# FFN0's last two sums formed token-major, and the work between FFN0 and attention 1 spread over both stages

## The diff under test

FFN0's last two sums (the second round) are formed with tokens on the partitions: each step's down product is four blocks of 128 rows by 256 features, with g as the stationary operand. The residual enters as matmuls with the identity at the first step of a sum, and the two biases as matmuls at its last. The sum of rows 0 to 511 is ready eight steps before the end; its norms, transposes, the projections of k, of both q blocks and the values are placed beside the last eight steps. The sum of rows 512 to 1023 is kept after the last step, and its norms, transposes and projections are placed in attention 1: in its lead-in and at fixed positions of its ring. Some buffers have other addresses, the second load of q and k is issued at unit 5 in place of 0, and the early loads and splits of FFN1's first experts come one or two units later.

```diff
+    MID = 3 * N0 + ULAG
+
+    def tokens5(i):
+
+        return PS[:, 5 + i // 2, D * (i % 2):D * (i % 2) + D]
+
+    class Mid:
+
+
+
+        kept = sem("mid_kept")
+        stat, step = sem("mid_stats"), sem("mid_power")
+        scaled, x, y = sem("mid_scaled"), sem("mid_x"), sem("mid_normal")
+        ft, fhi, flo = sem("mid_turned"), sem("mid_hi"), sem("mid_lo")
+
+        @staticmethod
+        def keep(act, hf):
+            act.wait_ge(s_dn, N0 * (3 + hf))
+            for j in range(2):
+                act.activation(y_h[hf][:, 2 * j:2 * j + 2, :], PS[:, 5 + j, :].rearrange("p (t d) -> p t d", d=D), ACT.Copy)\
+                   .then_inc(Mid.kept, 1)
+
+        @staticmethod
+        def moments(dve, hf, second):
+            at = 16 * hf + 8 * second
+            for i in range(4):
+                if second:
+                    dve.wait_ge(Mid.x, 4 * hf + i + 1)
+                else:
+                    dve.wait_ge(Mid.kept, 2 * hf + i // 2 + 1)
+                dve.bn_stats(stats[:, i, :], x_res[:, 4 * hf + i, :] if second else y_h[hf][:, i, :]).then_inc(Mid.stat, 1)
+            dve.wait_ge(Mid.stat, at + 4)
+            for i in range(4):
+                dve.bn_aggr(mv[:, i, :], stats[:, i, :]).then_inc(Mid.stat, 1)
+
+        @staticmethod
+        def power(pool, hf, second):
+            at = 6 * hf + 4 * second
+            pool.wait_ge(Mid.stat, 16 * hf + 8 * second + 8)
+            pool.tensor_scalar(rstd[:, 0:4], mv[:, 0:4, 1], EPS, None, ALU.add).then_inc(Mid.step, 1)
+            pool.wait_ge(Mid.step, at + 1)
+            pool.tensor_tensor(rstd[:, 0:4], rstd[:, 0:4], mhalf[:, 0:4], ALU.pow).then_inc(Mid.step, 1)
+            if not second:
+                pool.tensor_scalar(nmean[:, 0:4], mv[:, 0:4, 0], -1.0, None, ALU.mult).then_inc(Mid.step, 1)
+                pool.wait_ge(Mid.step, at + 3)
+                pool.tensor_tensor(nmean[:, 0:4], nmean[:, 0:4], rstd[:, 0:4], ALU.mult).then_inc(Mid.step, 1)
+
+        @staticmethod
+        def scale(act, hf, i):
+            act.wait_ge(Mid.step, 6 * hf + 4)
+            act.activation(y_h[hf][:, i, :], y_h[hf][:, i, :], ACT.Identity, bias=nmean[:, i:i + 1], scale=rstd[:, i:i + 1])\
+               .then_inc(Mid.scaled, 1)
+
+        @staticmethod
+        def add(eng, hf, i):
+            t = 4 * hf + i
+            eng.wait_ge(Mid.scaled, t + 1)
+            eng.tensor_tensor(x_res[:, t, :], x_res[:, t, :], y_h[hf][:, i, :], ALU.add).then_inc(Mid.x, 1)
+
+        @staticmethod
+        def normal(dve, hf, i):
+            dve.wait_ge(Mid.step, 6 * hf + 6)
+            dve.tensor_scalar(y_h[hf][:, i, :], x_res[:, 4 * hf + i, :], mv[:, i, 0:1], rstd[:, i:i + 1],
+                              ALU.subtract, ALU.mult).then_inc(Mid.y, 1)
+
+        @staticmethod
+        def turn(pe, hf, banks):
+            pe.wait_ge(Mid.y, 4 * hf + 4)
+            for c, bank in enumerate(banks):
+                for i in range(4):
+                    m = pe.transpose(PS[:, bank, P * i:P * i + P], y_h[hf][:, i, P * c:P * c + P], ident[:])
+                m.then_inc(Mid.ft, 1)
+
+        @staticmethod
+        def hi(act, hf, c, bank):
+            act.wait_ge(Mid.ft, 2 * hf + c + 1)
+            act.activation(xhi[:, c, HALF * hf:HALF * hf + HALF], PS[:, bank, :], ACT.Copy).then_inc(Mid.fhi, 1)
+
+        @staticmethod
+        def lo(dve, hf, c, bank):
+            h = slice(HALF * hf, HALF * hf + HALF)
+            dve.wait_ge(Mid.fhi, 2 * hf + c + 1)
+            dve.tensor_tensor(xlo[:, c, h], PS[:, bank, :], xhi[:, c, h].bitcast(F32), ALU.subtract).then_inc(Mid.flo, 1)
+
...
+            def down_by_tokens(k):
+                q, n = divmod(k, N0)
+                hf = q % 2
+                if n == 0:
+                    if q == 3:
+                        pe.wait_ge(Mid.kept, 2)
+                    for i in range(4):
+                        for c in range(NC):
+                            pe.matmul(tokens5(i)[:, P * c:P * c + P], res_t[:, c, HALF * hf + P * i:HALF * hf + P * i + P],
+                                      ident[:], start=i % 2 == 0 and c == 0, stop=False, skip_group_check=True)
+                for i in range(4):
+                    t = slice(P * i, P * i + P)
+                    mm = product(pe, tokens5(i), lambda c: g_hi[:, k % 3, t], lambda c: g_lo[:, k % 3, t],
+                                 lambda c: w_dn_hi[:, n, :], lambda c: w_dn_lo[:, n, :], 1, start=False, stop=False,
+                                 skip_group_check=True)
+                    if n == N0 - 1:
+                        pe.matmul(tokens5(i), wt0[:, q % 2, t], bst[:], start=False, stop=False, skip_group_check=True)
+                        mm = pe.matmul(tokens5(i), sel[:, 0, :], bsd_st[:], start=False, stop=True, skip_group_check=True)
+                mm.then_inc(s_dn, 1)
+
             def down(k):
                 q, n = divmod(k, N0)
                 pe.wait_ge(s_glo, k + 1)
-                if n == 0 and q:
+                if n == 0 and 0 < q <= 2:
                     pe.wait_ge(s_acc, 2 * q)
+                if q >= 2:
+                    down_by_tokens(k)
+                    return
...
+                if k == MID + 4:
+                    pe.wait_ge(s_wbe, E0 * NQ)
+                    pe.wait_ge(s_g, NK0 - 3)
+                    Mid.turn(pe, 0, (7, 0))
+                if k == MID + 5:
+                    pe.wait_ge(s_g, NK0 - 1)
+                    project1(pe, 0, (1, 2))
+                if k == MID + 6:
+                    pe.wait_ge(s_g, NK0)
+                    pe.wait_ge(s_si, NK0)
+                    project1(pe, 1, (3, 4))
+                if k == MID + 7:
+                    pe.wait_ge(Mid.flo, 2)
+                    project1(pe, 2, (0, 7))
+                    pe.wait_ge(s_sin, 1)
+                    values1(pe, 0, 1)
...
+                if k == MID:
+                    Mid.keep(act, 0)
...
+                if k == MID + 1:
+                    for i in range(4):
+                        Mid.scale(act, 0, i)
+                if k == MID + 4:
+                    for c, bank in enumerate((7, 0)):
+                        Mid.hi(act, 0, c, bank)
...
+                if k == MID + 3:
+                    Mid.moments(dve, 0, 1)
+                if k == MID + 4:
+                    for i in range(4):
+                        Mid.normal(dve, 0, i)
                 q = sum_slot(k - 1)
-                if q is not None:
+                if q is not None and q < 2:
                     hf = q % 2
...
+                if k == MID:
+                    Mid.moments(dve, 0, 0)
+                if k == MID + 4:
+                    for c, bank in enumerate((7, 0)):
+                        Mid.lo(dve, 0, c, bank)
+                if k == MID + 6:
+                    turned_by_rope(dve, 0, (1, 2))
+                if k == MID + 7:
+                    turned_by_rope(dve, 1, (3, 4))
...
+                if k == MID + 1:
+                    Mid.power(pool, 0, 0)
+                if k == MID + 2:
+                    for i in range(4):
+                        Mid.add(pool, 0, i)
+                if k == MID + 3:
+                    Mid.power(pool, 0, 1)
...
-    back0 = tokens_again("f0", xc_t, lambda pe, hf: pe.wait_ge(s_acc, 2 * NQ))
-    stages.append(back0)
-    work_f0 = sb("work_f0", [P, NT, D], F32, 70 * K)
-    post_f0 = pre1 = norms("to_attn1", work_f0, bank_tile, lambda dve, hf: dve.wait_ge(back0.ready, 4 * hf + 4))
...
-    LOAD1_AT = {-1: (0, 1, 2), 0: (3, 4)}
+    LOAD1_AT = {-1: (0, 1, 2), 5: (3, 4)}
...
+    def project1(pe, n, banks):
+        op, m, hf = units1[n]
+        pe.wait_ge(s_a1, len(a1_chunks))
+        pe.wait_ge(Mid.flo, 2 * hf + 2)
+        h = slice(HALF * hf, HALF * hf + HALF)
+        for r in range(2):
+            if op == "q":
+                hi, lo = (lambda c: w1q_hi[:, r, c, P * m:P * m + P]), (lambda c: w1q_lo[:, r, c, P * m:P * m + P])
+            else:
+                hi, lo = (lambda c: w1k_hi[:, r, c, :]), (lambda c: w1k_lo[:, r, c, :])
+            mm = product(pe, PS[:, banks[r], :], hi, lo, lambda c: xhi[:, c, h], lambda c: xlo[:, c, h], NC)
+        mm.then_inc(s_qk1, 1)
...
+        PROJ_AT = (0, 3, 6)
+        TURN_AT, VALUES_AT = -3, 8
+        RING = [(TURN_AT, "turn", 1), (VALUES_AT, "values", 1)] + [(at, "project", 3 + i) for i, at in enumerate(PROJ_AT)]
+
+        @staticmethod
+        def scalar(act, s=None, slot=None):
+            if s is None:
+                part1_hi(act, 0)
+                Mid.keep(act, 1)
+                part1_hi(act, 1)
+                part1_hi(act, 2)
+                for i in range(4):
+                    Mid.scale(act, 1, i)
+                return
+            if s == Project1.TURN_AT:
+                for c in range(NC):
+                    Mid.hi(act, 1, c, slot["turn", 1] + c)
+            for i, at in enumerate(Project1.PROJ_AT):
+                if s == at + 2:
+                    part1_hi(act, 3 + i)
+
+        @staticmethod
```

(204 more changed lines are left out.)

19 lines of the change are left out of this document (11 added, 8 removed).

## What the kernel has to compute

```python
x = L0_attn_x                                       # 1 x 1024 x 256, fp32
x = x + layernorm(attn0(layernorm(x), ...))         # 16 heads of 16, low-rank updates on q, k, v, o
x = x + layernorm(ffn0(layernorm(x), ...))
x = x + layernorm(attn1(layernorm(x), Wq, Wk, Wv, Wo))
x = x + layernorm(ffn1(layernorm(x), ...))          # 8 experts, top-p weights

def ffn0(xt):                                       # 2 rounds, 6 routed experts and 2 shared
    res = xt
    for j in range(2):
        gate = xt @ Wg[j] + bg[j]
        w = softmax(where(in_top_6_of_8(gate), gate, -inf))
        h = xt @ Wup[n] + bup[n]
        h = silu(h @ Wsw[n] + bsw[n]) * h
        out = sum_n (h @ Wdn[n] + bdn[n]) * w[:, n]
        out = out + swiglu(xt @ Wsu + bsu) @ Wsd + bsd
        xt = res + out
    return xt

def attn1(x):                                       # causal, 16 query heads, 4 key heads, rope
    Q, K, V = heads(x @ Wq), heads(x @ Wk), heads(x @ Wv)
    Q, K = rope(Q), rope(K)
    return merge(softmax(causal(Q @ K.T / 4)) @ V) @ Wo
```

## Baseline

| what | us |
| --- | --- |
| time, median of 3 runs | 942.67 (942.33 to 944.22) |
| the profiled execution's own time | 939.27 |
| its span | 937.5 |
| TensorE busy | 828.1 (88%) |
| VectorE busy | 586.6 (63%) |
| ScalarE busy | 467.3 (50%) |
| GpSimd busy | 366.0 (39%) |

### One profiled run, no edit

How to read it: one execution, slowest core, us unless ns; L and a number is a source line. 1 busy time by engine, 2 the same in 40 slices (tenths; PEclk the granted TensorE clock), 3 DMA queues, 4 the chain that set the end, 5 groups by cost and what they waited for, 6 DMA issues and landing times.

```text
span 937.5 us, 13825 instructions
## 1 busy us (share of the span) xinstructions
PE 828.1 (88%) x5048; PEld 536.0 (57%) x5048; DVE 586.6 (63%) x892; ACT 467.3 (50%) x904; POOL 366.0 (39%) x452
## 2 busy tenths in 40 slices
PE   7768899999858999975689999986999999999994
PEld 5523333333457777764534434355788888888883
DVE  5677789997175777766366777626644444444444
ACT  4126778878656556543125676745423333333423
POOL 3111112441034562524434345512236556555622
PEclk9859999999979999997759999995999999999998
DMA  7886451200001000000793100000110111010001
GB/s 237 177 160 121 85 92 47 70 2 2 2 0 77 17 2 1 0 1 1 226 167 92 48 2 2 2 2 1 68 68 1 67 68 50 19 68 1 1 1 45
DMA packets 22183, 49.01 MB, mean 52 GB/s; under 512 B 5252, under 2 KB 9540, under 8 KB 20836
## 3 DMA queue, kind: packets, MB, share of 16 engines
q0 software_dynamic: 11040, 31.27, 13.3%
q1 hardware_dynamic: 10932, 16.79, 7.0%
q10 hardware_dynamic: 144, 0.07, 0.0%
HBM read 36.58 MB, written 13.63 MB: 54 GB/s over the span
## 4 chain that ended last, share of the span: by engine, by line
PE 52%; DVE 6%; ACT 5%; issue 3%; POOL 2%; DMA 1%; ACTq 0%; DVEq 0%; POOLq 0%
PE PS L543 36%; PE PS L826 4%; PE PS L808 4%; PE PS L777 2%; ACT pt L867 2%; PE PS L782 1%; DVE f_g L1314 1%; DMA q_t<-scr_q 1%; DVE stats L321 1%; ACT g_hi L1222 1%; DVE h_lo L1325 1%; PE PS L1662 1%; PE PS L796 1%; POOL rstd L335 1%; PE PS L1128 1%
## 5 line engine op out<-in xcount | busy, mean ns | idle before, releaser
L901 DVE TENSOR_REDUCE mx<-PS 128x2 f32<-128x1024 f32 (+1 forms) x224 | 247.0, 1110 | 54.1 <-PE PS L777 27.9
L867 ACT ACTIVATE pt<-PS 128x512 f32<-128x512 f32 x448 | 222.9, 549 | 91.4 <-PE PS L808 91.2
L1798 DVE TENSOR_TENSOR m_glo<-m_g,m_ghi 128x512 fp32r<-128x512 f32 x64 | 82.6, 1290 | 127.6 <-ACT m_ghi L1778 127.6
L826 PE MATMUL PS<-pt,vaug 128*32 128x256 f32 (+1 forms) x1664 | 141.7, 390 | 1.7 <-ACT o_t L876 0.7
L1814 POOL TENSOR_TENSOR m_sw<-m_s,wb 128x512 f32<-128x512 f32 x64 | 82.7, 1292 | 137.9 <-ACT m_s L1644 112.3
L777 PE MATMUL PS<-k_t,q_t 64*128 64x512 f32 (+1 forms) x448 | 100.6, 445 | 31.3 <-DMA q_t<-scr_q 22.5
L1644 ACT ACTIVATE m_s<-PS 128x512 f32<-128x512 f32 x64 | 38.3, 598 | 165.6 <-PE PS L543 165.6
L808 PE MATMUL PS<-q_t,k_t 64*128 64x512 f32 x448 | 109.4, 484 | 6.7 <-ACT pt L867 6.0
L808 PEld LDWEIGHTS PS<-q_t,k_t 64*128 64x128 f32 x448 | 43.6, 189 | 101.2 <-ACT pt L867 85.1
L543 PE MATMUL PS<-xhi,w_hi 128*128 128x512 f32 x256 | 100.6, 393 | 0.0
L543 PE MATMUL PS<-xhi,w_lo 128*128 128x512 f32 x256 | 100.3, 392 | 0.0
(11 more groups left out here) (238 smaller groups left out, 1429.9 us busy)
## 6 DMA issues: line engine op xcount, KB each, us to landing
stage<-in_w_f POOLq DMA_DIRECT2D x7, 1536.0 KB, 6.9
k_t<-scr_k POOLq DMA_DIRECT2D x6, 512.0 KB, 5.7
stage<-in_w_f POOLq DMA_DIRECT2D x6, 512.0 KB, 3.9
k_t<-scr_k POOLq DMA_DIRECT2D x8, 256.0 KB, 5.4
scr_k<-parts SPq DMA_DIRECT2D x8, 256.0 KB, 3.4
q_t<-scr_q POOLq DMA_DIRECT2D x8, 256.0 KB, 7.4
q_t<-scr_q POOLq DMA_DIRECT2D x4, 512.0 KB, 6.3
q_t<-scr_q POOLq DMA_DIRECT2D x2, 1024.0 KB, 11.0
```

The source lines that it names most:

```text
L826: m = pe.matmul(PS[32 * j:32 * j + 32, 7, lo - 256 * half:256], vaug[:, kt, w:w + 32], pt[:, s % 4, par, lo:hi], start=kt == 0, stop=s + 1 ...
L867: act.activation(pt[:, s % 4, par, q0:HALF], PS[:, 4 + (2 * s + par) % 3, q0:HALF], ACT.Exp, scale=0.25).then_inc(s_e, 1)
L901: dve.tensor_reduce(mx[:, u % 4, qt:qt + 5:4, kh], PS[:, 2 * (n % 2):2 * (n % 2) + 2, 0:w], AX.X, ALU.max).then_inc(s_max, 1)
L1798: dve.tensor_tensor(m_glo[:, k % 3, :], m_g[:, k % 2, :], m_ghi[:, k % 3, :].bitcast(F32), ALU.subtract)\
```

## Timing with the edit

Slower: a run takes 2.0% more time than it did.

The changed kernel takes 962.43 us (median of 4 runs, 960.29 to 965.32) beside 943.44 us for the kernel before (a fourth run joined the three with the median 942.67): slower by 19 us, ratio 1.0203 with a 95% interval of 1.017 to 1.0235.

A forecast was written before the change was run, and what follows sets the result against it. TensorE was taken to bound the feed-forward network and attention 1, but not the stretch between. A 32 us gain against prices of 12, 12 and 5 was given as 9 us left: 934 us, range 924 to 944.

The forecast's parts named there:

- a gain of 32 us between the two stages: Last down product to first scores of attention 1: an estimated 20 us in place of 52, with rows 0 to 511 out.
- the first price: Feed-forward network ends later: 6 us for both token-major sums, 6 us for transposes, projections and norms in its last steps.
- the second and third: Attention 1: about 12 us of moved projections, values and transposes; 5 us of delays to VectorE's maxima and GpSimd's masks.
- strongest way to be wrong: Norms hold the network's last steps, half-clock projections cost double, rope sums hold masks: 37 against 32 us, 948 us; slower 0.18.
- The predicted wait of GpSimd's masks behind the rope sums: First units of attention 1: moved slots, rope sums and waits delay masks and VectorE's maxima, 5 us in all.
- TensorE's total work does not fall: Whole kernel: the change moves TensorE's work without reducing its total; stated beside the likely gain of 9 us.

## Looking back

### Why the prediction was wrong

The prediction was 934 us (924 to 944), a gain of 9; the kernel takes 962.43 us, a loss of 19. Its sum was a gain of 32 us between the two stages against three prices: 12 for a later end of the feed-forward network, 12 for moved work in attention 1, and 5 for the waits that this work brings. As written these leave 3 us and not 9, so the sum was also added up wrong, by 6 us; the loss does not hang on that. In the traced executions the gain was 32.1 us, the first price 16.3, and the second and third together 39.2; with 0.7 us behind attention 1 that is their difference of 24.1 us, of which the medians show 19.

**The gain of 32 us was right.** From the end of the last down product to the first scores of attention 1 there are 19.8 us in place of 51.9. The estimate was 20.

**The first price, the later end of the network, was too small: 16.3 us for 12.** The token-major form itself is cheap: the first quarter that uses it takes 35.8 us in place of 34.4. The last quarter, with the norms and projections beside it, goes from 23.9 to 37.8 us from its first transposed gate rows to its last down product. The chain of waits of the kernel after shows how the inserted work holds the g chain:

```profile
408.47 0.85 POOL f_sw L1537
409.32 3.25 POOL x_res L1180 x4
...
412.60 0.44 DVE stats L1153
...
413.44 0.65 DVE f_g L1488
```

GpSimd does four residual adds (3.25 us), VectorE's statistics wait for them, and f_g, which the next down products need, waits behind the statistics in VectorE's queue. The Trainium skill, page "TensorE: Matmul & The Clock Gate", section "Architectural detail: the array is 16× 32×32, not 1× 128×128", calls the queues of ScalarE, VectorE and GpSimd strict FIFO. This chain agrees: f_sw is ready at 409.32, and f_g, which reads it, starts 4.1 us later, behind the statistics.

**The step that failed is the cost of rows 512 to 1023 inside attention 1: 12 us of work and 5 us of waits were predicted, and attention 1 grew by 39.2 us, from 154.0 to 193.2.** This is the main cause of the slower time. With the transposes, projections and values of these rows left out, and in place of their q and k a load that waits for no new store, attention 1 takes 157.5 us, and the kernel runs 11.4 us under the one before, although the network ends 18 us later there. With the same work put ahead of the first scores, the kernel is 3.7 us over the one before in place of 19.0. The 39.2 us have three parts, with half a microsecond of rest.

- 16.6 us are one wait that the sum did not have at all. The ring forms the score tiles of unit 8 in unit 3, and they need q of rows 512 to 1023. The last of these projections ends near 495, its rope and split near 507, the store at 513, the load at 528. GpSimd waits for that store, and its masks behind it hold TensorE for 2.4 us; then TensorE stands 9.1 us for the load, the masks and exponentials behind it stand too, and unit 4 runs partly at half clock. The prediction counted the round trip of the first rows and had no term for that of the second. With a load that does not depend on the new store, units 3 and 4 together fell from 28.6 to 11.7 us. The loads of expert weights beside it are not what makes it long: with these three units later, the wait was still 8.5 us.
- 19.5 us are the work in units 0 to 2, priced at 12, and at 17 with its waits. Its own products take 18.5 us of the chain of waits below: transposes 1.99, three projections 5.24, 4.12 and 2.85, values 4.26. Only the last projection runs at full clock throughout; the first runs at half clock, and the value products start every 0.21 us, from the twelfth on, in place of 0.11. At full clock the same work would take about 12 us (an estimate: three times 2.85, 24 times 0.11, half of 1.99). So the 12 us were the right count at the wrong clock. The prediction named the half clock only as its strongest way to be wrong, where the loss of attention 1 was still put too low. With the load that waits for no new store, this part shows its whole size, 23 us: units 0 to 2 take 65.9 us with the work and 42.8 without it.
- 2.6 us are the expert split that the change put one unit later, in unit 14, where GpSimd has a mask to do.

The predicted wait of GpSimd's masks behind the rope sums is there, but it costs about 1 us where the chain of waits of the kernel after shows it, between the first two projections:

```profile
474.44 5.24 PE PS L550 x12
...
481.08 0.72 POOL qf L1688
...
482.31 0.77 POOL pt L750 x2
...
484.02 4.12 PE PS L550 x12
...
491.97 2.85 PE PS L550 x12
...
498.97 4.26 PE PS L550 x24
```

The three parts do not simply add up when they are taken away: with the load made free of the new store alone, the medians fell by 9 us and not by 16; in its trace unit 2 ran at half clock (9.5 us for 6.0).

**"TensorE's total work does not fall" was right**, and its busy time even rises by 14.7 us, part of it because the same columns take longer at half clock. The prediction's strongest way to the other side (948 us) named the clock and the held masks, but not the round trip through DRAM.

### What to carry to other kernels

Work that is moved into a stage must be ready when that stage first touches its result, and a stage that forms tiles ahead touches it far ahead of the loop iteration that bears its name: here in unit 3 for unit 8. Count the whole round trip (projection, rope, split, store, load: 34 us here, from 494.8 to 528.5) back from that point. And price moved TensorE work at the clock of the place where it lands: most of the first unit, which follows a DMA wait, ran at half clock, and a projection cost 5.2 us there and 2.9 us at full clock.

### What the runs showed of the hardware

The granted clock fell to half while TensorE was not idle. In the change, the 24 value products of 128x128 by 64 columns followed each other without a gap, and after 11 of them the step between starts went from 0.11 to 0.21 us. With the reload made free of the new store, the same happened, TensorE was then busy all the time, and the clock stayed low for some 17 us (about 501 to 518). Windows of that run:

```profile
500.00:504.00 4.00, 4.00 (x28) 3.94 (x31) 0.15 (x2) 0.00 (x0) 0.00 (x1) 0.64 0.03 6
...
508.00:512.00 4.00, 4.00 (x24) 1.44 (x22) 2.35 (x3) 1.46 (x6) 1.74 (x5) 0.50 0.81 304
...
516.00:520.00 4.00, 4.00 (x31) 1.63 (x27) 2.16 (x3) 1.68 (x6) 1.80 (x6) 0.72 0.25 95
```

With these products in the lead-in, units 1 and 2 kept the full clock (6.6 and 6.1 us for 12.9 and 9.5). So these products cost more than their own time: unit 2, which holds none of them, was 3.4 us longer at half clock. In the change the clock was back after 7 us; why it took 17 us with the free reload, no run shows.

After the DMA wait in unit 3, TensorE also works at half clock. The Trainium skill, page "TensorE: Matmul & The Clock Gate", section "HAM oscillation — how this bites in real kernels", tells of a kernel whose TensorE falls back to half rate in its DMA waits. The change's trace agrees in that TensorE comes out of 9.1 us without a matmul at half clock, with PEclk 0.50 at 530 to 540. But the fall itself came earlier, about 517, after the 2.4 us in which TensorE stood for GpSimd, so this trace cannot show what the DMA wait would have done alone. With the expert loads three units later it was the same: PEclk is 0.50 at 516 to 517, and the wait begins at 516.75.
